# Clearing of pad rows before the last three batches, first tiles' rows loaded inside the attention block, and the last batch's P times V in another PSUM bank

**Trace summary.** The page is one execution under the profiler, slowest core; times in us unless marked ns, Lnnn a source line. Parts: engine busy times, 40 slices in busy tenths (PEclk is TensorE's granted clock), DMA queues, the critical chain, the costliest instruction groups (busy, mean ns, idle before and its releaser), DMA issues. The chain is left out here.

```text
span 2173.5 us, 63929 instructions
## 1 busy us (share of the span) xinstructions
PE 2088.7 (96%) x24158; PEld 1851.8 (85%) x24158; DVE 1458.1 (67%) x3319; ACT 1307.3 (60%) x3073; POOL 878.8 (40%) x1283
## 2 busy tenths in 40 slices
PE   6999999999999999999999999999998499999995
PEld 5788888888888888888888888888887399999994
DVE  5777777777777777777777777777775333333333
ACT  2466666666666666666666666666665377777771
POOL 5434444444444444444444444444431133343331
PEclk9999999999999999999999999999999799999997
DMA  6555555555555555555555555555547644333334
GB/s 169 149 139 139 139 138 144 136 141 134 135 139 146 141 136 138 136 137 141 141 142 140 139 136 145 140 137 138 136 127 254 198 116 114 61 61 59 60 56 136
DMA packets 215087, 288.53 MB, mean 133 GB/s; under 512 B 83416, under 2 KB 146748, under 8 KB 214524
## 3 DMA queue, kind: packets, MB, share of 16 engines
q1 hardware_dynamic: 176684, 208.02, 35.5%
q0 software_dynamic: 31184, 68.44, 14.1%
q10 hardware_dynamic: 6912, 7.99, 1.3%
HBM read 100.74 MB, written 41.29 MB: 65 GB/s over the span
## 5 line engine op out<-in xcount | busy, mean ns | idle before, releaser
L689 DVE TENSOR_REDUCE max_part<-max_ps 100x1 f32<-100x512 f32 x1508 | 972.7, 654 | 349.0 <-PE max_ps L999 322.8
L556 ACT ACTIVATE probs<-score_ps 128x400 f32<-128x400 f32 x1498 | 735.5, 503 | 410.4 <-PE score_ps L982 400.1
L982 PE MATMUL score_ps<-q_stack,k_stack 97*128 97x200 f32 (+1 forms) x2996 | 598.7, 282 | 2.8 <-DVE max_part L689 1.2
L999 PE MATMUL max_ps<-k_stack,q_stack 96*100 96x512 f32 x1508 | 584.9, 388 | 1.3 <-DVE max_part L689 1.0
L982 PEld LDWEIGHTS score_ps<-q_stack,k_stack 97*128 97x128 f32 (+1 forms) x2996 | 463.5, 183 | 68.2 <-issue 30.3
L477 POOL TENSOR_TENSOR ctx_hi<-ctx_raw,zero_col 128x256 fp32r<-128x256 f32 (+1 forms) x384 | 213.3, 586 | 616.6 <-PE v_ps L1013 603.9
L1052 PE MATMUL pv_ps<-probs,v_ones 128*17 128x100 f32 x12288 | 304.8, 250 | 5.8 <-ACT pv_out L571 3.4
L1052 PEld LDWEIGHTS pv_ps<-probs,v_ones 128*17 128x17 f32 x12288 | 257.4, 98 | 51.9 <-issue 37.0
L482 POOL TENSOR_TENSOR ctx_lo<-ctx_raw,ctx_hi 128x256 fp32r<-128x256 f32 (+1 forms) x384 | 258.9, 705 | 7.5
L999 PEld LDWEIGHTS max_ps<-k_stack,q_stack 96*100 96x100 f32 x1508 | 252.6, 168 | 8.2 <-DVE max_part L689 4.1
L614 ACT ACTIVATE k_hl<-k_ps,bk_c 128x512 fp32r<-128x512 f32 (+1 forms) x192 | 127.2, 662 | 208.7 <-PE k_ps L1030 189.4
(11 more groups left out here) (203 smaller groups left out, 2633.2 us busy)
## 6 DMA issues: line engine op xcount, KB each, us to landing
k_stack<-k_hl SPq DMA_DIRECT2D x496, 128.0 KB, 2.6
ctx_raw<-in_ctxT POOLq DMA_DIRECT2D x63, 512.0 KB
k_stack<-k_hl SPq DMA_DIRECT2D x496, 64.0 KB, 2.5
k_stack<-k_hl SPq DMA_DIRECT2D x252, 105.0 KB
w_all<-in_w SPq DMA_DIRECT2D x24, 640.0 KB, 8.8
ctx_raw<-in_ctxT POOLq DMA_DIRECT2D x32, 420.0 KB
k_stack<-k_hl SPq DMA_DIRECT2D x252, 52.5 KB
x_t<-rows_by_expert SPq DMA_DIRECT2D x86, 134.5 KB
```

What stands on the lines that cost most here:

```text
L556: act.activation(probs[0:tw, n % PROBS, :], score_bank(n)[0:tw, 0:UH * SQ], ACT.Exp, scale=SCALE).then_inc(exp_done, 1)
L689: dve.tensor_reduce(max_part[b % 2][:, h, j:j + 1], max_bank(m)[0:SQ, 0:CW[j]], AX.X, ALU.max).then_inc(max_read, 1)
L982: ins = pe.matmul(score_bank(n)[0:TW[i], 2 * SQ * p:2 * SQ * (p + 1)], k_stack[b % 2][:, 2 * u + p, 128 * i:128 * i + TW[i]], q_stack[b % ...
L999: pe.matmul(max_bank(m)[0:SQ, 0:CW[j]], q_stack[b % 3][0:96, h // 2, SQ * (h % 2):SQ * (h % 2) + SQ], k_stack[b % 2][0:96, h // 2, k0[j]:k ...
```

**Starting point.**

| what | value |
|---|---|
| median of 3 runs | 2171.48 us (2168.44 to 2171.71) |
| the profiled execution's own time | 2175.21 us |
| its span in the profile | 2173.5 us |
| mean granted TensorE clock | 0.979 |
| busy: PE, PEld, DVE, ACT, POOL | 2088.7, 1851.8, 1458.1, 1307.3, 878.8 us |

**Task.**

```python
x = x + tanh(g_xattn) * attention(layernorm(x), ctx)      # x: 32 x 100 x 256, ctx: 32 x 1444 x 256
h = layernorm(x)
probs = softmax(h @ Wr + br); top_vals, top_idx = top_k(probs, 3); ew = softmax(top_vals)
for e in range(12):
    sel = top_idx == e; mask = sel.any(-1)
    w_e = sum(where(sel, ew, 0)) / max(sel.sum(), 1)       # one weight per expert
    y = relu(h @ w1[e] + b1[e]) @ w2[e] + b2[e]            # 256 -> 640 -> 256
    out += mask * (w_e * y)
phi = sigmoid(relu(out.mean(1) @ Wp1 + bp1) @ Wp2 + bp2)   # one per batch
x = x + tanh(g_ffn) * out * (1 - 0.8 * (phi > 0.7))
```

**Change tried.** The pads are cleared at slot 384 (before: 404), from the counts of all batches but the last three. Each of the 12 DMAs now writes 448 rows (4 contiguous rows from each of 112 partitions) where it wrote 256, and all 12 are issued by SP (before: 9 by SP, 3 by ACT). The scatters of the last three batches come behind the wait for the clearing, where only the last batch's did. The first four tiles' rows are loaded by SP at the end of the attention block, once the tile table is written and the scatters have landed, into buffers at an address that both blocks know. The last batch's P times V uses the bank `max_ps[0]`, zeroed at slot 390, in place of `pv_ps`. GpSimd drains before it fills the zero rows at slot 378. The loads of the stacked queries move from slot 12b-1 to slot 12b+1.

```diff
-REGION = B * SQ + 2 * RT
+LATER = 448
+REGION = (B - 3) * SQ + LATER
+AHEAD = 5
+ROWS_AT = 4 * XW + 12
-PAD_SLOT = NT * (B - 1) + AT_PV + 11
+PAD_SLOT = NT * B
+        x_t = [nc.alloc_sbuf_tensor_at(f"x_t{p}", [128, XW], F32,
+                                       offset=first + ROOM + 4 * (NE + 1) * D + ROWS_AT * p) for p in range(AHEAD)]
+        rows_in = [ctx.enter_context(nc.semaphore(f"x_in{p}")) for p in range(AHEAD)]
...
                 row = eng.value_load(table[0:1, 3 * TILES + e:3 * TILES + e + 1], min_val=0,
-                                     max_val=NE * REGION - 2 * RT)
-                eng.dma_start(xs[bass.ds(row, 2 * RT), :].rearrange("(r p) d -> p r d", p=128),
-                              zero_rows.unsqueeze(1).broadcast_to([128, 2, XW])).then_inc(cleared, 16)
+                                     max_val=NE * REGION - LATER)
+                eng.dma_start(xs[bass.ds(row, LATER), :].rearrange("(p r) d -> p r d", r=4),
+                              zero_rows[0:LATER // 4].unsqueeze(1).broadcast_to([LATER // 4, 4, XW])).then_inc(cleared, 16)
+        def pv_bank(b):
+            return max_ps[0] if b == B - 1 else pv_ps
...
# sync
-                b = batch_at(g, AT_XQ + 4)
+                b = batch_at(g, AT_XQ + 6)
...
                 if g == PAD_SLOT:
-                    clear_pads(sp, range(0, 9))
+                    clear_pads(sp, range(NE))
+            sp.wait_ge(tiles_listed, 1)
+            first_rows = [sp.value_load(table[0:1, TILES + t:TILES + t + 1], min_val=0, max_val=NE * REGION - RT)
+                          for t in range(AHEAD - 1)]
+            sp.wait_ge(scattered, 16 * TOPK * B)
+            for t, row in enumerate(first_rows):
+                sp.dma_start(x_t[t][:], xs[bass.ds(row, RT), :]).then_inc(rows_in[t], 16)
...
# gpsimd
                     pool.wait_ge(ctx_split, NC * B)
+                    pool.drain()
                     pool.memset(zero_rows, 0.0).then_inc(tail_consts, 1)
...
-                    if b == B - 1:
+                    if b == B - 3:
                         pool.wait_ge(cleared, 16 * NE)
...
# scalar
-                    act.activation(pv_out[:], pv_ps[:, 0:4 * SQ], ACT.Copy).then_inc(pv_read, 1)
+                    act.activation(pv_out[:], pv_bank(b)[:, 0:4 * SQ], ACT.Copy).then_inc(pv_read, 1)
-                    if b == B - 1:
-                        clear_pads(act, range(9, NE))
...
# vector: the table's row of pad starts moves from batch 31's output stage to slot 385
+                if g == NT * B + AT_MAX:
+                    dve.wait_ge(max_read, MAXES * B)
+                    dve.memset(max_ps[0][:], 0.0).then_inc(pv_zero, 1)
+                if g == PAD_SLOT + 1:
+                    dve.wait_ge(small_done, SMALL_NO["pads", 0] + 1)
+                    dve.tensor_tensor(table[0:1, 3 * TILES:], small_ps[0:1, 0:NE], base[0:1, :],
+                                      ALU.add).then_inc(small_read, 1)
...
# tensor
-                    wait(pe, pv_read, b)
+                    if b == B - 1:
+                        pe.wait_ge(pv_zero, 2)
+                    else:
+                        wait(pe, pv_read, b)
...
-                    pe.wait_ge(counted, B)
+                    pe.wait_ge(counted, B - 2)
...
# experts, sync: the loads of tiles 0 to 3 are gone from here
-            for t in range(AHEAD - 1):
-                load_rows(t)
```

More of the change, by code:

```diff
@@ L111, in program @@
         b2_w = nc.alloc_sbuf_tensor_at("b2_w", [128, NE + 1, D], F32, offset=first + ROOM)
+        x_t = [nc.alloc_sbuf_tensor_at(f"x_t{p}", [128, XW], F32,
+                                       offset=first + ROOM + 4 * (NE + 1) * D + ROWS_AT * p) for p in range(AHEAD)]
+        rows_in = [ctx.enter_context(nc.semaphore(f"x_in{p}")) for p in range(AHEAD)]
         attention(nc, x, ctxT, g_xattn, wqT, bq, wkT, bk, wvT, bv, woT, bo, wr, br,
-                  xs, ys, x1s, qd, table, wexp, w_all, b2_w, w1, b1, w2, b2)
-        experts(nc, xs, ys, x1s, table, wexp, w_all, b2_w, g_ffn, w1, b1, w2, wp1, bp1, wp2, bp2, out)
+                  xs, ys, x1s, qd, table, wexp, w_all, b2_w, x_t, rows_in, w1, b1, w2, b2)
+        experts(nc, xs, ys, x1s, table, wexp, w_all, b2_w, x_t, rows_in, g_ffn, w1, b1, w2, wp1, bp1, wp2, bp2, out)
 def attention(nc, x, ctxT, g_xattn, wqT, bq, wkT, bk, wvT, bv, woT, bo, wr, br,
-              xs, ys, x1s, qd, table, wexp, w_all, b2_w, w1, b1, w2, b2):
+              xs, ys, x1s, qd, table, wexp, w_all, b2_w, x_t, rows_in, w1, b1, w2, b2):
     with ExitStack() as ctx:
@@ L289, in attention @@
         table_done = sem("table_done")
+        tiles_listed = sem("tiles_listed")
         cleared = sem("cleared")
@@ L957, in _ @@
             dve.wait_ge(table_done, 1)
-            step(dve.tensor_copy(table[0:1, 0:3 * TILES].rearrange("p (i t) -> p i t", i=3),
-                                 small_ps[0:1, 0:3 * 128].rearrange("p (i t) -> p i t", i=3)[:, :, 0:TILES]))
+            dve.tensor_copy(table[0:1, 0:3 * TILES].rearrange("p (i t) -> p i t", i=3),
+                            small_ps[0:1, 0:3 * 128].rearrange("p (i t) -> p i t", i=3)[:, :, 0:TILES]).then_inc(tiles_listed, 1)
         @block.tensor
@@ L1051, in times_v @@
                         for h in range(UH):
-                            ins = pe.matmul(pv_ps[32 * h:32 * h + VW, u * SQ:u * SQ + SQ],
+                            ins = pe.matmul(pv_bank(b)[32 * h:32 * h + VW, u * SQ:u * SQ + SQ],
                                             v_ones[b % 2][:, i, UH * u + h, :],
@@ L1146, in _, with experts @@
             ins.then_inc(table_done, 1)
-def experts(nc, xs, ys, x1s, table, wexp, w_all, b2_w, g_ffn, w1, b1, w2, wp1, bp1, wp2, bp2, out):
+def experts(nc, xs, ys, x1s, table, wexp, w_all, b2_w, x_t, rows_in, g_ffn, w1, b1, w2, wp1, bp1, wp2, bp2, out):
     with ExitStack() as ctx:
@@ L1159, in sem @@
             return ctx.enter_context(nc.semaphore(name))
-        AHEAD, OUT, SLOTBUFS = 5, 4, 6
+        OUT, SLOTBUFS = 4, 6
         PARTS, TPP = 5, B * SQ // 128
         STORES = [1, 2, 4, 6, 6, 6]
-        sb("room_of_weights", [128, ROOM // 4 + (NE + 1) * D])
+        sb("room_of_weights", [128, ROOM // 4 + (NE + 1) * D + AHEAD * ROWS_AT // 4])
         ident = sb("ident2", [128, 128])
@@ L1170, in experts @@
         w2_c = [sb(f"w2_c{p}", [128, FM, D]) for p in range(2)]
-        x_t = [sb(f"x_t{p}", [128, XW]) for p in range(AHEAD)]
         xT = sb("xT", [128, KD, RT])
@@ L1203, in experts @@
         own = sem("own2")
-        x_in = [sem(f"x_in{p}") for p in range(AHEAD)]
         late_in = {e: sem(f"late_in{e}") for e in range(FIRST_EXPERTS, NE)}
@@ L1299, in load_rows @@
                 sp.wait_ge(always, 1)
-                sp.dma_start(x_t[t % AHEAD][:], xs[bass.ds(row, RT), :]).then_inc(x_in[t % AHEAD], 16)
-            for t in range(AHEAD - 1):
-                load_rows(t)
+                sp.dma_start(x_t[t % AHEAD][:], xs[bass.ds(row, RT), :]).then_inc(rows_in[t % AHEAD], 16)
             for e in range(FIRST_EXPERTS, NE):
@@ L1392, in places @@
                 column[t] = dve.value_load(table[0:1, bass.ds(t + 2 * TILES, 1)], min_val=0, max_val=NE)
-                dve.wait_ge(x_in[t % AHEAD], 16 * (t // AHEAD + 1))
+                dve.wait_ge(rows_in[t % AHEAD], 16 * (t // AHEAD + 1))
                 wait(dve, slot_ready, t)
@@ L1461, in transpose_x @@
             def transpose_x(t):
-                pe.wait_ge(x_in[t % AHEAD], 16 * (t // AHEAD + 1))
+                pe.wait_ge(rows_in[t % AHEAD], 16 * (t // AHEAD + 1))
                 wait(pe, xT_ready, t)
```

**Forecast.** The prediction took TensorE as the limit until slot 384, its work there unchanged, with only the drain of the last batches able to move. 15 us of waiting less 3 (join) and 2 (bank) made 10 us more: 2181 us, between 2164 and 2188.

**After the run.** Change in run time: +0.6%.

The changed kernel took 2183.47 us, the median of 6 runs (2179.50 to 2187.81); the kernel before, on the same chip, 2171.60 us. The ratio is 1.006, with a 95% interval of 1.005 to 1.007: 11.9 us slower. The profiled execution of the changed kernel took 2182.26 us with a span of 2180.5 us, 7.0 us more than the span of the one before, whose 2175.21 us are 3.6 above its median; one pair of executions shows where time went, not the exact median.

What follows compares the result with a forecast made beforehand.

Steps and rivals of the forecast that it cites:

- Batch 31's row behind the clearings: Drain of the last batches: the row of negative maxima, behind 5.8 MB on SP's queue, lands near 1682 us, not 1667.
- the 15 us counted: Drain: TensorE, in order, stands still about 15 us longer, waiting for batch 31's row of negative maxima.
- SP is busy with them until about 1663, so the issue is hardly late; the data are: Drain, SP queue: twelve clearings at 1.2 us an issue barely delay the row's issue; their data delay its landing.
- the 21 us counted for the data: Drain: the clearings' 5.8 MB at 272 GB/s take 21 us from 1660.5, so the row lands near 1682.
- the 2166 us that the forecast named for that case: Rival in the drain: clearings pass beside the weights, row lands near 1667, only gains remain; faster by over 0.2%: 0.27.
- The join of the two blocks: Attention to experts: no 2.32 us scatter wait and earlier first rows, less SP's address reads and loads: 3 us gained.
- The bank for the last batch's P times V: Last batch: a separate bank removes part of a 3.42 us wait, as exponentials ended almost as late: 2 us gained.
- The other moves lie off the path: Rest of the change, the later query loads among it: no term in the sum.
- The forecast of 10 us more: Whole kernel: 15 - 3 - 2 = 10 us more, 2181 us; chance of slower by over 0.2%: 0.58.

**Why the prediction was right, and where it was not.**

**The main cause.** The change put 5.8 MB of zeros for pad rows onto SyncE's queue just where the last three batches need it. With that part alone put back (256 rows an expert, after the attention's last tiles) the kernel took 2163.43 us, 9.1 less than the kernel before and 20.0 less than the changed kernel's 2183.47. So the early clearing costs some 20 us and the rest of the change gives 9; measured were 11.9 us slower. With the clearing at its new place, but of the old 256 rows, the kernel took 2171.43 us: of the 20 us, 8 come with the place and 12 with the larger clearings (448 rows from 112 partitions).

**Batch 31's row behind the clearings: right in what waits.** The forecast was that the small transfer of negative maxima (6.2 KB, needed by batch 31's scores), behind the clearings in a first-in first-out queue, lands near 1682 us in place of 1667 and that TensorE stands still meanwhile. It released the scores at 1681.68 us, after 22.9 us of idle TensorE against 0.64 before. The wait was longer than the 15 us counted because batch 31 was ready 7.7 us earlier than before. That the place behind the clearings makes it wait, and not full DMA engines as such, was shown by issuing it and batch 30's 100 KB of rows, x_res, on GpSimd's empty queue: TensorE's wait for the row fell to 4.4 us, and x_res was there 6.0 us after its issue, while the clearings on SyncE's queue took 14.5 us in the median. The Trainium skill (page "DMA: Bandwidth & Descriptors", section "Queues, rings and completion order") says that a DMA engine takes turns between the queues it has work for, and takes each queue's descriptors in order; the trace agrees.

**"SP is busy with them until about 1663, so the issue is hardly late; the data are": wrong.** The size came from 1.2 us an issue for the clearings in the kernel before. Here SyncE needed 28.9 us for twelve, 2.4 each, until 1671.3, and the row was issued at 1673.6, 18 us after it was ready; only the last 8 us passed between its issue and its landing. Of the 14.5 us by which it released the scores later than in the kernel before, 10.6 are the later issue (1673.62 against 1663.04) and 3.9 the longer way from issue to landing (8.0 us against 4.1). On GpSimd's empty queue it still took 7.5 us from issue to landing, so little of the delay is data ahead of it in SyncE's queue. Each clearing reads its address into a register and then issues: in the kernel before, and in the changed one, the view of these lines shows (ns, shortest/median/longest)

```profile
L314 SPq TENSOR_LOAD <-table x9: 268/290/775, 1706.2 to 1717.4; - x9
...
L316 SPq DMA_DIRECT2D rows_by_expert<-ctx_raw x9: 372/372/655, 1707.5 to 1718.1; - x9
```

```profile
L321 SPq TENSOR_LOAD <-table x12: 277/1134/1460, 1641.3 to 1669.4; - x12
...
L323 SPq DMA_DIRECT2D rows_by_expert<-ctx_raw x12: 582/682/2432, 1642.3 to 1670.7; - x12
```

The read rose from 0.29 to 1.13 us and single issues up to 2.4. Full DMA engines alone do not do it: they were full while the old clearings ran, too (a share of 1.13 from 1712 to 1717 us), and with 256 rows an expert in place of 448, at the new place, the twelve took SyncE 16.7 us, or 1.4 each, and the row landed 14.2 us earlier. Over the twelve, SyncE went through 200 GB/s of zeros in the changed kernel (5.8 MB in 28.9 us), 198 with 256 rows an expert (3.3 MB in 16.7 us), and 93 with 224 rows from half the partitions (2.9 MB in 31.1 us), where from 1665 to 1675 us the DMA engines moved no more than 97. That fits issues that are held to the pace of the data ahead of them, so that the 21 us counted for the data came back as SyncE's time; no run tests this by itself. That forecast and trace meet near 1682 us is in part luck: SyncE began the clearings at 1642.3, some 6 us earlier than forecast (twelve of 1.2 us that end at 1663), and took 28.9 us for them in place of 14.

**The row as the only thing that waits: too narrow.** The sum held one wait. With the clearings issued behind the row the kernel took 2190.60 us, and with the small transfers on GpSimd's queue 2187.57 us, although the row's wait was gone or down to 4.4 us. GpSimd's scatter of batch 29 waits for the same clearings (30.2 and 24.1 us), and batch 30's normalization stands behind it, so TensorE stopped there (21.9 and 7.6 us) and then worked at a granted clock of 0.50 to the end of the drain. So a row in time was not enough for the 2166 us that the forecast named for that case.

**The gains.** The join of the two blocks was counted with 3 us, for a last scatter that no longer waits 2.32 us and for first rows that land earlier. It gave 3.6 (13.5 us against 17.1 from the last counts to the first expert matmul), and by the rows: with the clearing alone put back the last scatter waits 2.18 us again, and the stretch is 13.2 us (1710.44 to 1723.67). The bank for the last batch's P times V was counted with 2 us from a wait of 3.42; with the old bank back in the changed kernel the time was 2183.21 us and the wait 0.23 us, so it gave nothing that can be measured. The 6.7 us which the drain (batch 31's first scores to the last counts) took less in the profile are not its work: the kernel before with the query loads alone moved, in the old bank, took 48.6 us for it (1664.06 to 1712.64), against 54.4 and 47.7, and with the new bank and the clearing put back, without a wait for the row, it was 48.4 (1662.06 to 1710.44). "The other moves lie off the path" missed the later query loads: they let the first keys go to their stack earlier (SyncE issued the first at 20.27 us in place of 23.56), and the read-out of batch 0's P times V came at 125.99 us in place of 133.30. Alone they gave 3.0 us (2167.32 against 2170.29), not clear of noise. What makes up the rest of the 9 us was not separated.

The forecast of 10 us more came near the 11.9 measured by luck in part: the loss (15 us against 20) and the gains (5 us against 9) were both sized too small.

**What to carry to other kernels.**

Bulk writes that nothing needs yet still cost when they are moved forward onto a queue that also carries small transfers of the critical path, and when an in-order engine waits for them ahead of other work: look for every consumer, not the first. A transfer that is moved must be priced in its new place and at its new size, for the engine that issues it as well as for its data: 1.2 us an issue became 1.4 at the new place with the old 256 rows, and 2.4 with 448. Here the better kernel is the change without its early clearing: clear as late as before, and keep the early row loads and the later query loads (2163.43 us).

**What the runs showed of the hardware.**

- The issue of a DMA can hold the issuing engine: the load of 100 KB, issued behind 3.2 MB of zeros on ScalarE's queue, kept ScalarE for 20.2 us, where the same load took SyncE 0.42 us in the kernel before, issued behind six weight loads of 640 KB. What makes the difference was not tested.
- A register read from SBUF on SyncE took 0.29 us in the median between the clearings of the kernel before and 1.13 us between those of the changed kernel, with the DMA engines full both times.
- The clearings, writes of 1076 bytes a row to DRAM, filled the DMA engines at 177 to 236 GB/s from 1665 to 1690 us in the run with the clearings behind the row, where they made up most of the packets; from 1695 to 1700 us, with mostly weight loads, the same engines moved 404 GB/s.
- After the 22.9 us without work the granted clock was 0.50, the lower of TensorE's two levels (1.2 and 2.4 GHz), and still 0.50 in the stretch from 1685 to 1690 us; the drain from batch 31's first score to its last P times V took 33.4 us at a mean of 0.85, and 29.2 us at 1.00 in the run with the small transfers on ScalarE's queue, where TensorE had waited 1.35 us just before.
